# Recommender tower (embedding lookup, three CIN layers, MLP) on eight cores: right factors of the second chunk laid by DMA, layer 0 placed sooner, ids first, padded dense rows, tail copy in halves

## The diff under test

The right factors of t = 2 to 6 of the second chunk come by DMA instead of a spread matmul; t = 0 and 1 are spread as before. The second chunk's layer 0 ends at bank 7 of tile 0 and no longer at bank 8; later chunks' layer 0 ends at bank 4 of their fourth tile and no longer at bank 6. The ids are issued first, the three pieces of table A behind them on the same queue, and table B on ScalarE's queue once the ids have landed. The late weights (`wt1` and so on) are issued behind the second chunk's right factors. Dense input and its weights have 128 rows, 112 of them zeros. Two warming matmuls ahead of the last contraction are gone, and the last copy to `g_sb` is in two halves.

```diff
-LAID_FROM = 2
+EARLY = 2
+def lays_made(q, t):
+    return max(q - (t < EARLY), 0)
...
-SECOND = Plan({(0, 0): (2,), (0, 2): (3,), (0, 3): (4,), (0, 4): (LEFT,), (0, 5): (5,), (0, 6): (6,)},
-              {(0, 0): (2,), (0, 2): (3,), (0, 3): (4,), (0, 5): (5,), (0, 6): (6,)},
-              {(0, 1): (0,), (0, 2): (1,), (0, 3): (2,), (0, 4): (3,), (0, 5): (4,), (0, 7): (5,), (0, 8): (6,)},
-              (0, 8), (0, 8), (0, 9))
+SECOND = Plan({(0, 3): (LEFT,)},
+              {(0, 1): (2,), (0, 2): (3,), (0, 3): (4,), (0, 5): (5,), (0, 6): (6,)},
+              {(0, 1): (0,), (0, 2): (1,), (0, 4): (2,), (0, 5): (3,), (0, 6): (4,), (0, 7): (5, 6)},
+              (0, 7), (0, 7), (0, 9))
 LATER = Plan({(1, 5): (LEFT,)},
-             {(0, 0): (0,), (0, 5): (1,), (1, 0): (2,), (1, 5): (3,), (2, 0): (4,), (2, 5): (5,), (3, 0): (6,)},
-             {(0, 6): (0,), (1, 0): (1,), (1, 6): (2,), (2, 0): (3,), (2, 6): (4,), (3, 0): (5,), (3, 6): (6,)},
-             (3, 6), (3, 7), (3, 9))
+             {(0, 0): (0,), (0, 5): (1,), (0, 9): (2,), (1, 4): (3,), (1, 9): (4,), (2, 4): (5,), (2, 8): (6,)},
+             {(0, 6): (0,), (1, 0): (1,), (1, 6): (2,), (2, 0): (3,), (2, 5): (4,), (2, 9): (5,), (3, 4): (6,)},
+             (3, 4), (3, 5), (3, 7))
...
-WARM = (4, 2)
+WARM = 4
...
-        wt1d_sb = sb("wt1d_sb", [D, M1])
-        dense_sb = sb("dense_sb", [D, BT])
+        wt1d_sb = sb("wt1d_sb", [128, M1])
+        dense_sb = sb("dense_sb", [128, BT])
...
             sp.dma_start(ids_sb[:, :], a["ids"]).then_inc(ids_loaded, 16)
-            load_tables(sp, 1)
-            load_tables(sp, 2)
-            sp.dma_start(w2_flat[:, WA:WA + WB], a["tables"][:, WA:WA + WB]).then_inc(tab_b_loaded, 16)
+            for k in range(len(PIECES_A)):
+                load_tables(sp, k)
...
-            sp.wait_ge(x1_hi_made, 1)
-            for dst, src in ((wt1_sb[:, :, :], a["wt1"]), ...):
-                sp.dma_start(dst, src).then_inc(late_loaded, 16)
             def lay_right(q):
                 sp.wait_ge(left_kept, q + 1)
-                for t in range(NT0):
+                for t in [t for t in range(NT0) if lays_made(q, t)]:
                     sp.wait_ge(products_used, NT0 * (q - 1) + t + 1)
                     for i in range(ND):
...
-            lay_right(LAID_FROM)
+            lay_right(1)
+            for dst, src in ((wt1_sb[:, :, :], a["wt1"]), ...):
+                sp.dma_start(dst, src).then_inc(late_loaded, 16)
+            lay_right(2)
...
-            load_tables(act, 0)
             act.wait_ge(warm_made, 1)
             nc.scalar.activation(y_sb[:, :], h1[0:1, 0, :], ACT.Copy)
+            act.wait_ge(ids_loaded, 16)
+            act.dma_start(w2_flat[:, WA:WA + WB], a["tables"][:, WA:WA + WB]).then_inc(tab_b_loaded, 16)
...
-            keep_g(NT - 1)
+            act.wait_ge(g_made, NT)
+            g_last = g_ps[:, 0:FS * SB].rearrange("k (j b) -> k j b", b=SB)
+            for j0, j1 in ((0, FS // 2), (FS // 2, FS)):
+                nc.scalar.activation(g_sb[:, j0:j1, SB * (NT - 1):], g_last[:, j0:j1, :], ACT.Copy).then_inc(g_kept, 1)
...
             def multiply(q, t):
-                if q >= LAID_FROM:
-                    dve.wait_ge(right_laid[t], 16 * ND * (q - LAID_FROM + 1))
+                if lays_made(q, t):
+                    dve.wait_ge(right_laid[t], 16 * ND * lays_made(q, t))
...
             wait_read(ends[TURN])
-            warm(WARM[1], z3_ps)
             last(*which)
             contract(NT - 1)
             h1_first(1)
             pe.wait_ge(g_kept, NT)
             for j in range(F):
+                if j == FS // 2:
+                    pe.wait_ge(g_kept, NT + 1)
                 end = mm(z3_ps[:, 0:BT], w2_sb[:, j, :], g_sb[:, j, :], start=j == 0, stop=j == F - 1)
```

More of the change, by code:

```diff
@@ L134, in __init__ @@
         self.keep_x1_hi, self.keep_x1_lo, self.sum_x1 = {keep_x1_hi: (0,)}, {keep_x1_lo: (0,)}, {sum_x1: (0,)}
-EARLY = 2
-SECOND = Plan({(0, 0): (2,), (0, 2): (3,), (0, 3): (4,), (0, 4): (LEFT,), (0, 5): (5,), (0, 6): (6,)},
-              {(0, 0): (2,), (0, 2): (3,), (0, 3): (4,), (0, 5): (5,), (0, 6): (6,)},
-              {(0, 1): (0,), (0, 2): (1,), (0, 3): (2,), (0, 4): (3,), (0, 5): (4,), (0, 7): (5,), (0, 8): (6,)},
-              (0, 8), (0, 8), (0, 9))
+SECOND = Plan({(0, 3): (LEFT,)},
+              {(0, 1): (2,), (0, 2): (3,), (0, 3): (4,), (0, 5): (5,), (0, 6): (6,)},
+              {(0, 1): (0,), (0, 2): (1,), (0, 4): (2,), (0, 5): (3,), (0, 6): (4,), (0, 7): (5, 6)},
+              (0, 7), (0, 7), (0, 9))
 LATER = Plan({(1, 5): (LEFT,)},
-             {(0, 0): (0,), (0, 5): (1,), (1, 0): (2,), (1, 5): (3,), (2, 0): (4,), (2, 5): (5,), (3, 0): (6,)},
-             {(0, 6): (0,), (1, 0): (1,), (1, 6): (2,), (2, 0): (3,), (2, 6): (4,), (3, 0): (5,), (3, 6): (6,)},
-             (3, 6), (3, 7), (3, 9))
+             {(0, 0): (0,), (0, 5): (1,), (0, 9): (2,), (1, 4): (3,), (1, 9): (4,), (2, 4): (5,), (2, 8): (6,)},
+             {(0, 6): (0,), (1, 0): (1,), (1, 6): (2,), (2, 0): (3,), (2, 5): (4,), (2, 9): (5,), (3, 4): (6,)},
+             (3, 4), (3, 5), (3, 7))
 def due(entries, r, banks, n):
@@ L388, in _ @@
             sp.dma_start(b1_rows[:, :], bass.AP(a["b1"].tensor, 0, [[0, 128], [1, H]])).then_inc(bias_loaded, 16)
-            sp.wait_ge(x1_hi_made, 1)
-            for dst, src in ((wt1_sb[:, :, :], a["wt1"]), (wt1d_sb[:, :], a["wt1d"]), (dense_sb[:, :], a["dense"]),
-                             (wt2_sb[:, :, :], a["wt2"]), (wt3_sb[:, :], a["wt3"])):
-                sp.dma_start(dst, src).then_inc(late_loaded, 16)
             def lay_right(q):
                 sp.wait_ge(left_kept, q + 1)
-                for t in range(NT0):
+                for t in [t for t in range(NT0) if lays_made(q, t)]:
                     sp.wait_ge(products_used, NT0 * (q - 1) + t + 1)
@@ L403, in lay_right @@
                                      l0_left[first:first + F, q % 2, 0:WIDTH[q]]).then_inc(right_laid[t], 16)
-            lay_right(LAID_FROM)
+            lay_right(1)
+            for dst, src in ((wt1_sb[:, :, :], a["wt1"]), (wt1d_sb[:, :], a["wt1d"]), (dense_sb[:, :], a["dense"]),
+                             (wt2_sb[:, :, :], a["wt2"]), (wt3_sb[:, :], a["wt3"])):
+                sp.dma_start(dst, src).then_inc(late_loaded, 16)
+            lay_right(2)
             sp.wait_ge(looked_up, len(LOOKS))
@@ L410, in _ @@
                 sp.dma_start(w2_sb[:, js, :], a["w2"][:, js, :]).then_inc(late_loaded, 16)
-            for q in range(LAID_FROM + 1, Q):
+            for q in range(3, Q):
                 lay_right(q)
@@ L799, in _ @@
             pe.wait_ge(warm_made, 1)
-            warm(WARM[0])
+            warm(WARM)
             pe.wait_ge(blocks_made, 2)
@@ L1092 @@
         "wt1": Wt1[:3 * H].reshape(3, H, M1).transpose(1, 0, 2),
-        "wt1d": Wt1[3 * H:],
+        "wt1d": np.concatenate([Wt1[3 * H:], np.zeros((128 - D, M1), Wt1.dtype)], axis=0),
         "wt2": Wt2.reshape(C1, 128, M2).transpose(1, 0, 2),
@@ L1103 @@
         mine = slice(c * BT, (c + 1) * BT)
-        own = {"ids": ids[mine], "dense": dense[mine].T}
+        own = {"ids": ids[mine], "dense": np.concatenate([dense[mine].T, np.zeros((128 - D, BT), dense.dtype)], axis=0)}
         per_core.append({f"in_{name}": np.ascontiguousarray(x) for name, x in {**arrays, **own}.items()})
```

## What the kernel has to compute

```python
e = stack([tbl_f[ids[:, f]] for f in range(39)], axis=1)      # B x 39 x 16
Xi, res = e, []
for W, b in ((W0, b0), (W1, b1), (W2, b2)):                   # 128 channels each
    Xi = einsum('hjk,bjd,bkd->bhd', W.reshape(128, 39, -1), e, Xi) + b[None, :, None]
    res.append(Xi.sum(axis=2))
h = concatenate([*res, dense_ctx], axis=1)                    # 3*128 + 16
h = maximum(h @ W_top1 + b_top1, 0)
h = maximum(h @ W_top2 + b_top2, 0)
y = h @ W_top3
```

## The kernel as it stood

| | |
|---|---|
| time, median of 3 runs | 203.23 us (203.18 to 204.67) |
| profiled execution, its own time | 203.9 us |
| its span on the slowest core | 202.1 us |
| TensorE busy | 191.4 us (95%) |
| VectorE busy | 143.7 us (71%) |
| ScalarE busy | 111.2 us (55%) |
| GpSimd busy | 138.3 us (68%) |
| share of the chain that ended last | PE 85%, DVE 7%, unknown queue 3%, DMA 2% |

### Profiler output for the unedited kernel

One profiled execution on the slowest core, in us unless ns is written; L12 is line 12 of the kernel. 1 busy time (PEld: TensorE's weight loads), 2 busy tenths in 40 slices (PEclk: granted clock), 3 DMA queues, 4 the chain that ended last, 5 costly groups with the idle time before them and its releaser, 6 DMA issues.

```text
span 202.1 us, 3116 instructions; the slowest of 8 cores (199.7 to 202.1 us)
## 1 busy us (share of the span) xinstructions
PE 191.4 (95%) x913; PEld 150.6 (75%) x913; DVE 143.7 (71%) x438; ACT 111.2 (55%) x359; POOL 138.3 (68%) x145
## 2 busy tenths in 40 slices
PE   4883999999999999999999999999999999999995
PEld 3872999665677777767777776777777787887994
DVE  1608975847788789878676867999999889784001
ACT  3520564552667767678576667627465585783011
POOL 1757762134777898989999999987867888982000
PEclk9999699999999999999999999999999999999999
DMA  5899600522335555330002211000000000000000
GB/s 132 215 230 287 196 2 2 188 84 74 100 101 168 191 178 162 106 96 0 2 15 73 71 51 35 11 3 0 0 0 0 3 5 0 0 0 0 3 0 0
DMA packets 6691, 14.07 MB, mean 70 GB/s; under 512 B 1918, under 2 KB 3122, under 8 KB 6674
## 3 DMA queue, kind: packets, MB, share of 16 engines
q1 hardware_dynamic: 6050, 13.49, 22.2%
q0 software_dynamic: 480, 0.12, 0.6%
q10 hardware_dynamic: 144, 0.26, 0.5%
HBM read 9.25 MB, written 0.00 MB: 46 GB/s over the span
## 4 chain that ended last, share of the span: by engine, by line
PE 85%; DVE 7%; another core or an unknown queue 3%; DMA 2%; ACT 1%; issue 1%; DVEq 0%
PE y_ps L919 18%; PE y_ps L911 17%; PE y_ps L916 17%; PE x_ps L885 11%; PE g_ps L797 5%; PE y_ps L1025 4%; PE g_ps L928 4%; DMA ids_sb<-in_ids 2%; DVE emb L654 2%; DVE scaled L643 1%; DVE acc L769 1%; PE g_ps L866 1%; DVE x_lo L722 1%; PE y_ps L858 1%
## 5 line engine op out<-in xcount | busy, mean ns | idle before, releaser
L569 ACT ACTIVATE scaled<-y_ps,x_t 128x128 f32<-128x128 f32 x292 | 83.5, 369 | 51.6 <-PE y_ps L919 47.8
L769 DVE SCALAR_TENSOR_TENSOR acc<-y_ps,x_t,acc 128x128 f32<-128x128 f32 x300 | 84.3, 343 | 15.8 <-PE y_ps L919 15.0
L467 POOL TENSOR_TENSOR scaled<-scaled 128x512 f32<-128x512 f32 x57 | 76.3, 1339 | 24.3 <-ACT scaled L569 19.8
L911 PE MATMUL y_ps<-w_hi,x_hi 128*128 128x512 f32 (+1 forms) x160 | 72.9, 455 | 0.4 <-ACT x_hi L559 0.4
L919 PE MATMUL y_ps<-w_hi,x_lo 128*128 128x512 f32 (+1 forms) x160 | 62.6, 392 | 0.4 <-DVE x_lo L722 0.4
L916 PE MATMUL y_ps<-w_lo,x_hi 128*128 128x512 f32 (+1 forms) x160 | 62.4, 390 | 0.0
L911 PEld LDWEIGHTS y_ps<-w_hi,x_hi 128*128 128x128 f32 x160 | 30.1, 188 | 12.4 <-issue 3.7
L916 PEld LDWEIGHTS y_ps<-w_lo,x_hi 128*128 128x128 f32 x160 | 30.2, 188 | 10.6 <-issue 4.1
L919 PEld LDWEIGHTS y_ps<-w_hi,x_lo 128*128 128x128 f32 x160 | 30.1, 188 | 8.2 <-DVE x_lo L722 1.7
L885 PE MATMUL x_ps<-products,w_sb 117*128 117x512 f32 (+2 forms) x70 | 29.3, 510 | 0.0
L428 POOL DMA_INDIRECT emb<-in_tbl,ids_sb x15 | 15.0, 997 | 9.7 <-DMA ids_sb<-in_ids 3.7
(11 more groups left out here) (109 smaller groups left out, 163.7 us busy)
## 6 DMA issues: line engine op xcount, KB each, us to landing
products<-l_left SPq DMA_DIRECT2D x42, 78.0 KB
w_sb<-in_w SPq DMA_DIRECT2D x3, 832.0 KB, 5.1
g_sb<-in_w SPq DMA_DIRECT2D x2, 768.0 KB
products<-l_left SPq DMA_DIRECT2D x21, 58.5 KB
wt_sb<-in_wt SPq DMA_DIRECT2D x1, 768.0 KB, 4.5
w_sb<-in_tables SPq DMA_DIRECT2D x1, 640.0 KB
w_sb<-in_tables SPq DMA_DIRECT2D x1, 512.0 KB
g_sb<-in_w SPq DMA_DIRECT2D x1, 512.0 KB
```

What stands on the lines that cost most here:

```text
L467: nc.gpsimd.tensor_tensor(total, total, scaled[:, k, n, :], ALU.add).then_inc(pool_step, 1)
L569: end = nc.scalar.activation(scaled[:, g % 2, i, m * H:(m + 1) * H], y_ps[:, (NBANK * g + n) % YRING, m * H:(m + 1) * H], ACT.Copy, scale= ...
L769: nc.vector.scalar_tensor_tensor(into, y, x, into, ALU.mult, ALU.add).then_inc(stepped, 1)
L911: mm(out, hi, w1_hi[:, cols], start=True, stop=False)
```

## Measured

Slower: a run takes 1.8% more time than it did.

The changed kernel takes 207.12 us (median; 205.72 to 208.4), the kernel before 203.20 us beside it: a ratio of 1.0185, 95% interval 1.0157 to 1.0214. It is slower; the forecast was 202.2 us.

A forecast was written before the change was run, and what follows sets the result against it. TensorE was taken to bound the kernel from about 30 us on. The terms summed as 203.23 - 0.7 - 1.0 + 0.8 + 0.3 - 0.2 = 202.4 us, set to 202.2 us for sooner DMA landing, range 200.4 to 203.9 us.

The forecast's parts named there:

- 0.8 us lost in tile 0: Second chunk, column tile 0: saved spread matmuls turn into waits for DMA; tile 1 begins near 53 us, against 52.03 us.
- 0.3 us lost in tile 1: Third chunk: its right factors queue behind the second chunk's and the late weights, so VectorE waits 0.3 us.
- 0.7 us won at the head: Head: with the ids alone ahead, the chain of waits shortens by 0.7 us (0 to 1.2).
- 1.0 us won at the tail: Tail, last contraction and its eviction: padding, no warm matmuls and the copy in halves save 1.0 us.
- a piece each 0.79 us: Second chunk's right factors: the queue takes 12.70 us for 16 pieces, 0.79 us each; fifteen are issued by 48.8 us.
- 1.3 us had been counted for the landing: Second chunk, tile 0: after the fifteen pieces are issued by 48.8 us, about 1.3 us more to land.
- the waits at the start of tile 1: Tile 1: with layer 0 placed sooner, the waits for x_hi (0.43 us) and then x_lo go.
- what the ids gain is passed on to layer 1: Head: lookups, gathers and layer 0 all follow the ids, so their 0.7 us gain is passed on.
- the 0.44 us copy: Tail: the last contraction's eviction takes 0.44 us whole; copying in halves is part of the 1.0 us gain.
- Later chunks: 0.2 us forecast: Later chunks: placing layer 0 earlier removes x_lo waits, saving 0.2 us.
- The way to the other side: Tiles 0 and 1: late pieces block VectorE and starve the bank ring, costing 3 us, for 204.5 us; no own chance given.

## Review

### Why the prediction was wrong: the pieces were paced rightly, but what waits behind them was sized too small

The changed kernel took 207.12 us against 203.20 us (1.0185, interval 1.0157 to 1.0214), where 202.2 us had been forecast. Four terms of the forecast failed: 0.8 us lost in tile 0 became 2.1 us, 0.3 us lost in tile 1 became 1.0 us, 0.7 us won at the head came to nothing, and 1.0 us won at the tail to 0.5 us. The main cause is the DMA of the second chunk's right factors. With these factors spread by matmul again, by that chunk's old plan, and everything else as changed, the kernel took 202.57 us, 0.9942 of the kernel before; the changed kernel, run once more, took 205.98 us. That is 3.4 us by the medians (4.6 us from the 207.12 us); the stretches of the profiles account for 2.1 us in tile 0 and 1.0 us in tile 1.

**Second chunk, tile 0: right mechanism, size missed by 1.3 us.** The forecast said that one queue issues a piece each 0.79 us, that the saved spread matmuls turn into waits for the DMA, and that 0.8 us is lost. Lost were 2.1 us (17.82 instead of 15.70 us). The 15 pieces took 12.52 us to issue (one of them alone 1.36 us), where 11.9 us had been counted; the last product began 1.7 us after the last issue, where 1.3 us had been counted for the landing. Of the waits at the start of tile 1, counted as won, the one for x_hi went, but the weight load for x_lo still waited 0.32 us (0.49 us before). That the issue rate of one queue sets this was shown by giving a third of the pieces to ScalarE's queue: with the new plan kept, tile 0 fell to 15.0 to 16.2 us and the kernel to 202.95 us (0.9958 of the kernel before). While one queue issued, the DMA engines were busy 0.30 of the time. The Trainium skill, DMA: Bandwidth & Descriptors, section Issuing engines are not separate DMA queues, says that a second issuing engine saves only the time to initiate the DMAs, which is usually small beside the transfer. The first half agrees with this trace; the second does not hold for these pieces, whose issue takes 0.74 us each.

**VectorE and GpSimd also got in each other's way; what that cost was not separated.** The timeline of another core after the change:

```profile
42.44 1.28 POOL L472 TENSOR_TENSOR scaled<-scaled 128x512 f32<-128x512 f32 x1 [1.21 <-ACT scaled L576]
42.74 1.53 DVE L721 TENSOR_TENSOR products<-l_left,products 117x512 f32<-117x512 f32 x1 [0.90 <-DMA products<-l_left]
...
45.22 0.68 DVE L721 TENSOR_TENSOR products<-l_left,products 117x512 f32<-117x512 f32 x1
```

A product from two SBUF operands takes 0.68 us alone and 1.53 us when a GpSimd addition is running. It began at 42.74 us, the addition ended at 43.72 us, and the rest is 0.55 us, somewhat less than a product alone. Before, these products read one operand from PSUM and took 0.67 to 0.69 us. On the slowest core the last product of tile 0 took 0.69 us and waited for its piece, so the slowed ones ahead of it did not set the end there; the third chunk's first product, behind the late weights, took 1.57 us, and TensorE waited 0.95 us for it. With two queues the two cores whose third product took 1.61 and 1.75 us had the longest tile 0, 16.1 and 16.2 us, the others 15.0 to 15.5 us. The Trainium skill, SBUF — State Buffer, section SBUF: two separate sides, describes the port that these two engines share as an exclusive lock, for a VectorE operation with two SBUF inputs too; the row at 42.74 us agrees.

**Third chunk, tile 1: 0.3 us forecast, 1.0 us lost.** That the third chunk's pieces queue behind the late weights was in the forecast; the size was not. One piece was 5.45 us in flight and VectorE waited 3.4 us. With the weights issued behind those pieces, tile 1 lasted 8.52 to 8.64 us instead of 9.9 us, which is also less than the 8.9 us of the kernel before.

**Head: 0.7 us forecast, nothing gained.** The step that failed is that what the ids gain is passed on to layer 1. The ids were used at 2.62 us instead of 4.74 us, more than forecast, but layer 1 began no sooner: on the middle core at 34.8 us before and 34.9 us after. The chain of the slowest core runs through the tables (8.52 us) and then `w1` (13.09 us), and both kernels move the same 5.4 MB in the first 32 us (168 GB/s). With the old order put back the changed kernel took 206.26 us, beside 205.98 and 207.12 us for the two sets of the changed kernel itself; with the second chunk spread, 202.70 us with the old head and 202.57 us with the new.

**Tail: 1.0 us forecast, 0.5 us gained.** The padded matmuls follow each other at 0.22 us instead of 0.41 us (16 rows beside 128), and the last contraction no longer starts late behind them but waits 0.98 us for `x2`, as forecast. But it starts 0.25 us after `x2` is ready, and takes 0.78 us instead of 0.54 us in the chain; these two had been counted as nothing. And the 0.44 us copy, counted as a wait of its own, had ended at 186.22 us before the change, ahead of the two matmul pairs that TensorE had left until 186.38 us; halving it could win little.

**Later chunks: 0.2 us forecast, 0.85 us gained.** The first tiles of the third and fourth chunk are 0.45 us shorter each with layer 0 placed sooner; the visible wait of 0.19 us for x_lo was only a part of what it cost.

**What the sum leaves over: the start of layer 1, and the clock.** The parts give 3.1 - 1.4 = 1.7 us; the changed kernel lost 3.9 us in its first set of runs and 2.2 us in the second. In the first profile the slowest core began layer 1 at 37.91 us (36.33 us before the change), in the second at 35.56 us with the same program. On the core with 37.91 us TensorE waited 1.18 and 0.55 us for low parts of `w1`; its granted clock was 1.00 from 26 to 28 us and 0.57 from 28 to 31.2 us, so for most of that stretch at 1.2 GHz and not at 2.4 GHz. The warming matmuls ahead of the transposes, first on that core, then on one that was granted 1.00:

```profile
28.04 3.10 PE L808 MATMUL g_ps<-h 128*128 128x128 f32 x14 [0.55 <-DVE w_lo L692]
...
27.41 1.98 PE L808 MATMUL g_ps<-h 128*128 128x128 f32 x14 [2.14 <-DVE w_lo L692]
```

By these rows about 1.1 us of the 1.58 us between 36.33 and 37.91 us are the clock's (an estimate).

Tile 0 shows the same. One queue laid the second chunk's factors in four profiles of 8 cores (the changed kernel twice, with the old order of the head, and with the late weights behind the third chunk's pieces). On 27 of these cores tile 0 lasted 17.2 to 18.0 us, on five 18.7 to 19.2 us, and these five are the ones whose granted clock was 0.66 to 0.71 from 50 to 55 us and not 1.00. Their pieces landed no later: the last product of the 19.15 us tile began 14.87 us into it, that of a 17.82 us tile 14.89 us. TensorE had waited for pieces just before, 1.29 us for that last product. In the four profiles without this DMA or with it on two queues every core was granted 1.00 throughout these tiles. So the waits may cost some cores about 1.3 us a second time, and the time is that of the slowest core; that the waits bring the fall is not shown, since 27 cores had such waits and kept their clock. In tile 1 it was a piece: where that tile lasted 11.36 us, VectorE waited 5.0 us for one. How much each of these makes in the runs without a profile is open, and so is whether the new head makes late starts more frequent.

The way to the other side that the forecast named, pieces landing late, VectorE blocked in order and the bank ring starved for 3 us at tiles 0 and 1, came in part: the loss there was 3.1 us, but TensorE's waits were for products, and no wait of a layer 1 matmul for a bank is listed. That the sizes agree is chance in so far. By the forecast's own terms this way gives 204.3 us and not the 204.5 us stated.

### What to carry to other kernels

A DMA that replaces a matmul has to be issued: count the issues on the queue that makes them, from the moment the source is ready, and give them to two queues if the last one falls into the stretch that sets the end. Before a transfer that something waits for, look at what is queued ahead of it: bulk loads that nobody needs yet belong behind it. A transfer at the head of a chain is worth shortening only if the bytes that follow it do not set the same end.

### What the runs showed of the hardware

- Issuing a piece of 39 partitions took the queue 0.743 us at the least and in the median, the same for pieces of 78.0 and of 58.5 KB. Two queues together issued 15 pieces in 8.64 us, where one needed 12.52 us.
- The product of two SBUF operands grew from 0.68 to 1.53 us beside a GpSimd addition.
- A 16-row matmul between 128-row matmuls cost 0.41 us a pair, with 128 rows 0.22 us.
- 14 warming matmuls took 3.10 us where the granted clock was 0.57, and 1.98 us at 1.00. With its granted clock at 0.66 from 50 to 55 us a core took 19.15 us for tile 0, with pieces as early as in a tile of 17.82 us at 1.00.
